# A quantised network's LayerNorm and transposes moved into the cosine attention before it, and a PSUM copy moved from DVE to ACT

## The chip, the cores and the metric

The kernel runs as one program on all 8 cores of one Trainium2 chip. Its time is the device time of the slowest core, in microseconds (us). Each core has TensorE (PE), VectorE (DVE), ScalarE (ACT), GpSimd (POOL) and SyncE (SP); SP issues the DMAs. On-chip memory is SBUF (128 partitions) and PSUM (eight banks of 512 fp32 a partition).

## The reference, cut to what matters

Eight layers run one after another over x (64 x 128 x 128, fp32), each with a residual: cross-attention, feed-forward, and so on four times. The change touches the third and the fourth. The third is a cosine attention (16 heads of 64, keys and queries of unit length, no softmax) over a context of 77 tokens, with a LayerNorm and an mlp of 512 with an exact gelu inside. The fourth:

```python
def quantize_w8_per(w, axis):
    amax = jnp.clip(jnp.max(jnp.abs(w), axis=axis, keepdims=True), 1e-08, None)
    scale = 127.0 / amax
    ...
def quantize_a16(x):
    amax = jnp.clip(jnp.max(jnp.abs(x)), 1e-08, None)
    scale = 32767.0 / amax
    ...
hidden = gelu(quantize_a16(layernorm(x)) @ quantize_w8_per(W_in, 0) + b_in)
out = quantize_a16(hidden) @ quantize_w8_per(W_out, 1) + b_out
x = x + tanh(g_ffn[1]) * out
```

The scale of quantize_a16 is one number over the whole tensor, all 64 batches. So nothing can be multiplied before the normalised x of every batch has been looked at, and a second such point lies behind the gelu. Every core therefore does the first three layers and this one up to the gelu for all 64 batches, and the rest for its own eight (the last two groups of its order of batches).

## The kernel before, in words

A *group* is four batches (T = 4 tiles of 128 x 128); there are k.NG = 16, of which the last k.OWN = 2 are the core's own. x stays in SBUF (k.x). Each engine runs a program of its own, written out by hand in the order in which it executes, and the engines meet at semaphores: a wait at the head of an engine's queue holds everything behind it. Stages follow each other (k.begin waits until DVE has ended the stage before).

**LayerNorm.** ln_stats (DVE, four bn_stats, a pause, four bn_aggr), ln_rstd (POOL, two operations over 128 x 4), ln_apply (DVE, four tensor_scalar, L241), ln_transpose (PE, four transposes, L249). Their semaphores count groups in the order of all stages, which ln_first gives.

**CosineAttention.** Body of a group: four blocks b = 0..3, one batch each. Every block also makes the projections of the block after it ("ahead"). PE's order in a block: project keys (L1595 to L1597, six products), attend of the block before (L1643), key_value (L1609), project values, through_wo (L1624), project queries, turn_queries (L1633). The mlp of the group before is spread over blocks 1 to 3 (L1653, L1661, L1668), the context and input of the group after are turned in block 2 (L1562, L1570). ACT squares (L1735, L1739), copies (L1744, L1749, L1761, L1767) and takes square roots (L1755); the gelu (L1782) is in block 3 and brings two table loads a group. DVE sums the squares (L1932), inverts (L1940, L1944), scales the values (L1952), and copies the 128x1024 product of through_wo, *the matrix*, from PSUM to SBUF (L1960, copy_matrix). It also splits the turned context and input into a high and a low part (parts: L1923, L1925), the queries' at the end of block 2, and does the sums, norm_sums and residual (L1967 to L1999) of the group before. POOL makes the queries unit (L1863, 128x1024) in every block.

PE's projection of queries for the next group's block 0, in block 3, needs the queries' parts. PE's key projection of a block needs the matrix of the block before last copied, attend the matrix and the turned queries (L1761), and turn_queries the values.

**QuantFfn.** DVE prepares both weights (17 links, L2172 to L2191), then for each of the 16 groups norm: statistics of the next group, ln_apply, and the largest value (L2204). PE turns each normalised group, ACT copies it (L2138) to an area for all of them. Then one maximum over partitions on POOL (L2162), the scale, and a loop over 16 groups: integers (DVE, L2221 and L2224, one group ahead), up (PE, L2106, four products into four banks), gelu (ACT, L2145, four), largest hidden value (DVE, L2230). Then a second maximum, and the down products for the own groups.

## Time and profile before

| | us |
|---|---|
| median of 3 runs (2149.64 to 2150.73) | 2150.71 |
| the profiled execution, its own time | 2155.93 |
| its span, slowest core (core 4) | 2154.1 |
| spans of the eight cores | 2133.8 to 2154.1 |
| PE busy / weight loads busy | 1917.2 / 1465.3 |
| DVE / ACT / POOL busy | 1442.2 / 1054.7 / 628.1 |

Busy time is the time in which an engine has an instruction in hand. Matmuls overlap, so PE's busy time is no measure of its load. An idle time stands in brackets with the one that ended it. "issue" is time in which an engine waited for nothing that the profile shows.

### The profile page before, as it was taken

The numbers are of one execution on the slowest core, as the hardware profiler recorded it, in microseconds if no ns is written. First come the engines' busy times: TensorE is split into PE (matmuls) and PEld (weight loads), VectorE is DVE, ScalarE is ACT, GpSimd is POOL, SyncE is SP. The second block draws the span as 40 slices with busy tenths as digits, with TensorE's granted clock in tenths as the row PEclk, the third lists the DMA queues.
The fourth block names the chain that finished last, engine by engine and source line by source line (L and its number), as shares of the span: only waits on it lengthen the run. The fifth ranks groups of instructions, "written<-read, shape, count | busy, mean of one in ns | idle before, by whom it ended". The sixth has DMA issues, their size and how long they took to land.

```text
span 2154.1 us, 48057 instructions; the slowest of 8 cores (2133.8 to 2154.1 us)
## 1 busy us (share of the span) xinstructions
PE 1917.2 (89%) x19508; PEld 1465.3 (68%) x19508; DVE 1442.2 (67%) x3669; ACT 1054.7 (49%) x1595; POOL 628.1 (29%) x650
## 2 busy tenths in 40 slices
PE   6999999879999997999999999999953959578699
PEld 3666666668888885777777777777732336365498
DVE  3777776566666547777777777777638768548444
ACT  2555555434344424666666666666621724324221
POOL 2112211035545453233322223322203026253100
PEclk9999999979999998999999999999975975585599
DMA  6000000054453520000000000000010000210100
GB/s 197 9 9 9 9 12 6 3 129 93 94 107 80 113 47 13 5 4 4 5 7 5 4 5 4 5 5 1 1 40 0 0 18 1 69 42 1 39 1 11
DMA packets 33026, 64.86 MB, mean 30 GB/s; under 512 B 5465, under 2 KB 11464, under 8 KB 32040
## 3 DMA queue, kind: packets, MB, share of 16 engines
q1 hardware_dynamic: 31712, 61.43, 11.4%
q8 instruction: 156, 2.56, 0.5%
q14 instruction: 62, 0.51, 0.1%
q10 hardware_dynamic: 1096, 0.37, 0.1%
HBM read 60.70 MB, written 1.08 MB: 29 GB/s over the span
## 4 chain that ended last, share of the span: by engine, by line
PE 53%; DVE 14%; ACT 6%; issue 4%; POOL 2%; DMA 0%; DVEq 0%; SPq 0%; POOLq 0%; ACTq 0%
PE psum L1237 6%; PE psum L1215 3%; PE psum L1217 3%; PE psum L1643 3%; PE psum L1216 3%; PE psum L1661 3%; PE psum L1595 3%; PE psum L2387 3%; PE psum L1597 3%; PE psum L1596 3%; PE psum L1609 2%; PE psum L793 2%; PE psum L1624 2%; PE psum L2106 2%; PE psum L1633 2%
## 5 line engine op out<-in xcount | busy, mean ns | idle before, releaser
L1863 POOL TENSOR_TENSOR sb_arena<-sb_arena 128x1024 f32<-128x1024 f32 x64 | 122.7, 1917 | 462.4 <-DVE sb_arena L1944 462.4
L1316 POOL TENSOR_TENSOR sb_arena<-sb_arena 128x512 f32<-128x512 f32 x144 | 186.0, 1301 | 211.1 <-DVE sb_arena L1428 133.1
L1428 DVE TENSOR_TENSOR sb_arena<-sb_arena,psum 128x512 f32<-128x512 f32 x160 | 108.4, 685 | 163.7 <-PE psum L1217 114.3
L1932 DVE TENSOR_REDUCE sb_arena<-sb_arena 77x16 f32<-77x1024 f32 (+1 forms) x128 | 154.0, 1203 | 51.0 <-ACT sb_arena L1739 31.2
L1291 ACT ACTIVATE sb_arena<-psum 128x512 f32<-128x512 f32 x160 | 95.7, 598 | 188.5 <-PE psum L1217 185.5
L1595 PE MATMUL psum<-sb_rounded 128*77 128x512 f32 (+1 forms) x384 | 181.8, 474 | 5.6 <-DVE sb_rounded L1925 3.9
L1237 PEld LDWEIGHTS psum<-sb_f_down,sb_arena 128*128 128x128 f32 x1280 | 165.8, 191 | 16.1 <-POOL sb_arena L1316 4.2
L531 ACT ACTIVATE sb_arena<-psum 77x1024 f32<-77x1024 f32 x128 | 130.9, 1024 | 93.5 <-PE psum L418 93.5
L1237 PE MATMUL psum<-sb_f_down,sb_arena 128*128 128x128 f32 x1280 | 168.9, 275 | 0.5 <-POOL sb_arena L1316 0.4
L1596 PE MATMUL psum<-sb_rounded 128*77 128x512 f32 (+1 forms) x384 | 152.3, 397 | 0.0
L1597 PE MATMUL psum<-sb_rounded 128*77 128x512 f32 (+1 forms) x384 | 152.1, 396 | 0.0
L233 POOL TENSOR_TENSOR sb_ln_ve<-sb_ln_mom,sb_eps 128x4 f32<-128x4 f32 x72 | 15.1, 210 | 431.9 <-DVE sb_ln_mom L227 431.9
L1215 PE MATMUL psum<-sb_rounded 128*128 128x512 f32 x320 | 140.6, 439 | 0.0
L1643 PEld LDWEIGHTS psum<-sb_arena 128*128 128x128 f32 x1024 | 122.5, 191 | 16.1 <-issue 10.4
L1643 PE MATMUL psum<-sb_arena 128*128 128x128 f32 x1024 | 126.1, 276 | 2.5 <-ACT sb_arena L1761 1.2
L1217 PE MATMUL psum<-sb_rounded 128*128 128x512 f32 x320 | 128.0, 400 | 0.0
L616 DVE TENSOR_REDUCE sb_arena<-psum 128x8 f32<-128x616 f32 x128 | 101.3, 792 | 38.6 <-PE psum L398 38.6
L1216 PE MATMUL psum<-sb_rounded 128*128 128x512 f32 x320 | 127.2, 397 | 0.0
L249 PE MATMUL psum<-sb_ident,sb_arena 128*128 128x128 f32 x224 | 48.7, 357 | 78.9 <-DVE sb_arena L241 75.9
L241 DVE TENSOR_SCALAR sb_arena<-sb_x,sb_ln_mom,sb_ln_rstd 128x128 f32<-128x128 f32 x288 | 103.7, 444 | 17.8 <-POOL sb_ln_rstd L235 17.8
L398 PE MATMUL psum<-sb_arena 32*128 32x308 f32 x512 | 104.7, 484 | 6.2 <-DVE sb_arena L616 6.2
L1739 ACT ACTIVATE sb_arena<-psum 128x1024 f32<-128x1024 f32 x64 | 65.4, 1022 | 82.9 <-PE psum L1597 82.9
(284 smaller groups left out, 4539.8 us busy)
## 6 DMA issues: line engine op xcount, KB each, us to landing
sb_arena<-f_spread SPq DMA_DIRECT2D x32, 1024.0 KB
sb_arena<-f_spread SPq DMA_DIRECT2D x2, 2048.0 KB
sb_arena<-in_ctx_T_dram SPq DMA_DIRECT2D x20, 154.0 KB, 2.2
sb_arena<-in_ctx_tok_dram SPq DMA_DIRECT2D x16, 154.0 KB
sb_x<-in_x_dram SPq DMA_DIRECT2D x2, 1216.0 KB, 16.2
sb_x_wide<-in_f_w_dram SPq DMA_DIRECT2D x1, 2048.0 KB, 8.1
sb_arena<-in_f_w_dram SPq DMA_DIRECT2D x4, 512.0 KB, 5.3
sb_x<-in_x_dram SPq DMA_DIRECT2D x1, 1152.0 KB, 11.6
```

The costliest lines, as they stand in the source:

```text
L531: act.activation(a.pT[m % 2][:, 2 * hf:2 * hf + 2, :], k.psum[0:S, a.ST[2 * hf]:a.ST[2 * hf] + 2, :], ACT.Exp).then_inc(s["exp"], 1)
L1215: pe.matmul(out, high, f.xh[g.u], start=True, stop=False)
L1216: pe.matmul(out, high, f.xl[g.u], start=False, stop=False)
L1217: return pe.matmul(out, low, f.xh[g.u], start=False, stop=True)
L1237: last = pe.matmul(k.bank(f.Y)[:, t * P:(t + 1) * P], f.h[c % f.ring][:, t * P:(t + 1) * P], w.down[:, c, :], start=(c == 0 and t == 0), s ...
L1316: pool.tensor_tensor(f.h[c % f.ring], f.prod[c % 2], f.spread[g.u][:, c, :], ALU.mult).then_inc(s["h"], 1)
L1595: pe.matmul(bank, high[:, own], w_high[:, cols], start=True, stop=False)
L1596: pe.matmul(bank, high[:, own], w_low[:, cols], start=False, stop=False)
L1597: last = pe.matmul(bank, low[:, own], w_high[:, cols], start=False, stop=True)
L1643: last = pe.matmul(k.bank(f.O)[:, b * P:(b + 1) * P], f.qts[:, p, :], f.ms[:, p, :], start=(p == 0), stop=(p == f.pairs - 1))
L1863: pool.tensor_tensor(q, q, f.inv[1].unsqueeze(2).broadcast_to([P, HEADS, f.hd]), ALU.mult).then_inc(s["qn"], 1)
L1932: dve.tensor_reduce(f.ss[j][0:n], f.sq[j][0:n].rearrange("p (h d) -> p h d", h=HEADS), AX, ALU.add).then_inc(s["ss" + e], 1)
```

## The change

1. **LayerNorm, turning and largest value of the quantised network** run for groups 0 to 14 inside the attention, spread over three groups' time: in the body of group n, DVE takes the statistics of group n-2 at block 2 and normalises it at block 3 (in place, into k.x, for groups 0 to 13); POOL's rstd for it is at block 2; PE turns group n-3 at block 0 (turn_finished, into the MISC bank), ACT copies it back into k.x (copy_finished), DVE takes its largest value at block 1. Group 14's part is done in the attention's tail, group 15 and the turns of 14 and 15 stay in the quantised network. x of groups 0 to 13 isn't read again after that, as each core goes on with its own two groups.
2. **The weights' quantisation** runs one step a group, at block 1 (prepare).
3. **The matrix** is copied by ACT: in a block behind the square root of the keys' norms and an mlp copy or the gelu, ahead of the context copy and the squares of the queries.
4. **The queries' parts** (parts(.., "q")) move from the end of block 2 to block 3, behind the square sums of the keys.
5. **integers** runs two groups ahead in the loop of gelus.
6. Semaphore orders follow (order_x1, order_f1), and buffers of the quantised network that are written during the attention lie above the attention's.

```diff
+    def order_x1(k, n):
+        return k.ln_first("xattn1") + n + max(0, n - 3)
+    def order_f1(k, n):
+        return k.ln_first("xattn1") + min(k.NG, n + 4) + n
... CosineAttention.pe
+        def turn_finished(g):
+            pe.wait_ge(k.s_xn, k.order_f1(g.n) + 1)
+            pe.wait_ge(s["fin"], g.n + 2)
+            for t in range(T):
+                last = pe.transpose(misc[:, t * P:(t + 1) * P], g.tile(k.x, t), k.ident[:])
+            last.then_inc(k.s_xT, 1)
...
+                if b == 0 and g.n > 2:
+                    turn_finished(g.back(3))
                 turn_queries(g, b, more)
...
         attend(k.last(f.stage), T - 1)
+        turn_finished(k.last(f.stage).back(2))
... CosineAttention.act
+        def copy_matrix(g, b):
+            m = g.n * T + b
+            act.wait_ge(s["mm"], m + 1)
+            wait(act, s["out"], m)
+            act.activation(f.ms.rearrange("p a b -> p (a b)"), f.slot(0), ACT.Copy).then_inc(s["ms"], 1)
+        def copy_finished(g):
+            act.wait_ge(k.s_xT, k.order_f1(g.n) + 1)
+            act.activation(g.tiles(k.x).rearrange("p t d -> p (t d)"), misc, ACT.Copy).then_inc(f.quant.s["xnT"], 1)
...
                 if b == 3 and has_prev:
                     gelu(g.prev())
+                copy_matrix(g, b)
                 if b == 1 and has_prev:
                     mlp(g.prev(), 1)
...
+                if b == 0 and g.n > 2:
+                    copy_finished(g.back(3))
... CosineAttention.pool
+                if b == 2 and g.n > 1:
+                    k.ln_rstd(pool, g.back(2), k.order_f1(g.n - 2))
... CosineAttention.dve
                 if more:
                     square_sums(*ahead, "k")
+                if b == 3 and has_next:
+                    parts(g.next(), "q")
+                if b == 1 and g.n > 2:
+                    f.quant.largest_turned(dve, g.back(3))
+                if more:
                     inverse_norms(*ahead, "k")
                     values(*ahead)
-                copy_matrix(g, b)
                 if b == 0 and has_prev:
                     sums(g.prev())
...
+                if b == 1:
+                    f.quant.prepare(dve, g)
+                if b == 3 and g.n > 1:
+                    f.quant.norm_finished(dve, g.back(2))
                 if more:
                     inverse_norms(*ahead, "q")
-                if b == 2 and has_next:
-                    parts(g.next(), "q")
+                if b == 2 and g.n > 1:
+                    dve.wait_ge(s["fin"], g.n - 1)
+                    k.ln_stats(dve, g.back(2), k.order_f1(g.n - 2))
...
         k.over_groups(f.stage, body)
+        beforelast = k.last(f.stage).prev()
+        dve.wait_ge(s["fin"], beforelast.n + 1)
+        k.ln_stats(dve, beforelast, k.order_f1(beforelast.n))
         sums(k.last(f.stage))
         norm_sums(k.last(f.stage))
+        f.quant.norm_finished(dve, beforelast)
+        f.quant.largest_normed(dve, beforelast)
+        f.quant.largest_turned(dve, beforelast.prev())
         residual(k.last(f.stage), last=True)
... QuantFfn, new functions
+    def norm_finished(f, dve, g):
+        k, u = f.k, g.u
+        dve.wait_ge(k.s_rstd, k.order_f1(g.n) + 1)
+        for t in range(T):
+            last = dve.tensor_scalar(f.normed(g)[:, t, :], g.tile(k.x, t), k.mom[u][:, t, 0:1], k.rstd[u][:, t:t + 1],
+                                     ALU.subtract, ALU.mult)
+        last.then_inc(k.s_xn, 1)
+    def largest_turned(f, dve, g):
+        dve.wait_ge(f.s["xnT"], g.n + 1)
+        dve.tensor_reduce(f.columns(f.amax_x, g, 1), f.turned(g), AX, ALU.max,
+                          apply_absolute_value=True).then_inc(f.s["amax"], 1)
+    def prepare(f, dve, g):
+        k, s, n, gate = f.k, f.s, g.n, f.k.tanh_g[:, 5:6]
+        wait(dve, s["link"], n)
+        if n < 7:
+            f.quantise(dve, n, f.win, f.win_amax, f.win_scale, f.win_step).then_inc(s["link"], 1)
+        elif n < 14:
+            f.quantise(dve, n - 7, f.wout, f.wout_amax, f.wout_scale, f.wout_step).then_inc(s["link"], 1)
...
... QuantFfn.dve
         def norm(g):
-            N = g.n
-            if N == 0:
-                k.ln_stats(dve, g, L0)
-            if N + 1 < g.count:
-                k.ln_stats(dve, g.next(), L0 + N + 1)
-            wait(dve, k.s_xT, L0 + N - 1)
-            wait(dve, s["amax"], N - 1)
-            k.ln_apply(dve, g, L0 + N, f.xn)
...
+            k.ln_stats(dve, g, k.order_f1(g.n))
+            k.ln_apply(dve, g, k.order_f1(g.n), f.xn)
+            f.largest_normed(dve, g)
...
         def largest_hidden(g, has_prev, has_next):
-            if has_next:
-                integers(g.next())
+            if k.two_ahead(g):
+                integers(g.next().next())
...
         k.weights_in(dve, f.stage)
-        prepare()
-        k.over_groups(f.stage, lambda g, has_prev, has_next: norm(g))
+        dve.wait_ge(s["link"], f.PREP)
+        norm(k.last(f.stage))
...
         integers(k.first(f.stage))
+        integers(k.first(f.stage).next())
```

## Rows read from the trace of the kernel before

**Rows 1.** which core is slowest; its span and mean granted TensorE clock

```profile
core 4: 2154.1 us, clock 0.908
```

**Rows 2.** busy time and (x instructions) by engine, PE PEld DVE ACT POOL, one group

```profile
927.28:974.59 47.31, 46.73 (x476) 35.78 (x477) 36.62 (x85) 31.61 (x43) 13.65 (x14) 1.00 0.02 5
```

**Rows 3.** chain of waits through one group: start us, length us, engine, written tile, line

```profile
949.70 0.46 ACT sb_arena L1739
...
954.13 2.28 DVE sb_rounded L1925
956.41 1.14 DVE sb_arena L1932
...
960.92 1.00 ACT sb_arena L1739
...
972.12 1.23 DVE sb_arena L1952
...
973.40 1.09 PE psum L1633 x8
...
974.62 0.42 PE psum L1595
```

**Rows 4.** the same chain, PE's own pieces in the half before

```profile
933.26 0.44 PE psum L1653 x4
...
938.10 0.87 PE psum L1633 x8
...
940.06 0.23 PE psum L1595
...
941.46 1.78 PE psum L1643 x16
```

**Rows 5.** the quantised network up to its first up-product, columns as in rows 2, PEclk

```profile
1608.54:1669.24 60.70, 18.56 (x69) 12.22 (x69) 54.48 (x258) 10.15 (x17) 19.85 (x33) 0.50 0.10 35
```

**Rows 6.** instructions in order of time, start us, length us, the quantised network's first part

```profile
1616.13 0.87 DVE L222 BATCH_NORM_STATS2 sb_ln_stats<-sb_x 128x6 f32<-128x128 f32 x4
...
1620.11 0.69 DVE L2204 TENSOR_REDUCE sb_arena<-sb_arena 128x1 f32<-128x512 f32 x1
...
1623.02 0.69 DVE L2204 TENSOR_REDUCE sb_arena<-sb_arena 128x1 f32<-128x512 f32 x1
...
1663.41 0.17 DVE L2209 TENSOR_REDUCE sb_arena<-sb_arena 128x1 f32<-128x16 f32 x1
...
1667.02 0.38 POOL L2162 PARTITION_ALL_REDUCE sb_arena<-sb_arena  x1 [5.74 <-issue]
...
1669.24 9.28 PE L2106 MATMUL psum<-sb_arena 128*128 128x512 f32 x16 [5.35 <-DVE sb_arena L2224]
```

**Rows 7.** the same view, the loop of gelus

```profile
1679.37 2.29 DVE L2230 TENSOR_REDUCE sb_arena<-sb_arena 128x1 f32<-128x2048 f32 x1 [0.29 <-ACT sb_arena L2145]
...
1680.30 6.79 ACT L2145 ACTIVATE sb_arena<-psum,sb_f_bin,sb_arena 128x512 f32<-128x512 f32 x8 [0.96 <-PE psum L2106]
...
1681.57 0.48 DVE L2221 TENSOR_SCALAR sb_arena<-sb_arena 128x512 f32<-128x512 f32 x1
```

**Rows 8.** the same view, the end of the attention

```profile
1578.74 0.69 DVE L1967 TENSOR_TENSOR sb_arena<-psum,sb_x_bo 128x512 f32<-128x512 f32 x1
...
1606.10 0.75 DVE L1993 SCALAR_TENSOR_TENSOR sb_arena<-sb_arena,sb_tanh_g,sb_x_b 128x512 f32<-128x512 f32 x1 [22.09 <-PE psum L1668]
```

**Rows 9.** groups by line and shape: busy us, mean ns, idle before and its releaser

```profile
L1960 DVE COPY sb_arena<-psum 128x1024 f32<-128x1024 f32 x64 | 77.6, 1213 | 5.2 <-PE psum L1624 3.6
...
L1749 ACT ACTIVATE sb_arena<-psum 128x1024 f32<-128x1024 f32 x64 | 65.6, 1025 | 0.0
```

**Rows 10.** order of time: the split of the queries, alone and beside POOL

```profile
825.90 0.69 DVE L1925 TENSOR_TENSOR sb_rounded<-sb_arena,sb_rounded 128x512 fp32r<-128x512 f32 x1
...
953.96 1.90 POOL L1863 TENSOR_TENSOR sb_arena<-sb_arena 128x1024 f32<-128x1024 f32 x1 [9.61 <-DVE sb_arena L1944]
...
954.13 2.28 DVE L1925 TENSOR_TENSOR sb_rounded<-sb_arena,sb_rounded 128x512 fp32r<-128x512 f32 x1
```

More of the change, by code:

```diff
@@ L1651, in mlp @@
                 wait(pe, s["fin"], N)
+                wait(pe, f.quant.s["xnT"], N - 1)
                 for t in range(T):
@@ L1827, in act @@
         k.over_groups(f.stage, body)
+        copy_finished(k.last(f.stage).back(2))
         for step in range(f.mc + 1):
@@ L1878, in pool @@
         k.over_groups(f.stage, body)
+        k.ln_rstd(pool, k.last(f.stage).prev(), k.order_f1(k.NG - 2))
         rstd2(k.last(f.stage))
@@ L1954, in values @@
                               f.inv[0][0:S].unsqueeze(2).broadcast_to([S, HEADS, f.hd]), ALU.mult).then_inc(s["vs"], 1)
-        def copy_matrix(g, b):
-            m = g.n * T + b
-            dve.wait_ge(s["mm"], m + 1)
-            wait(dve, s["out"], m)
-            dve.tensor_copy(f.ms.rearrange("p a b -> p (a b)"), f.slot(0)).then_inc(s["ms"], 1)
         def sums(g):
@@ L2074, in buffers @@
         k = f.k
+        assert k.OWN == 2
+        xn = k.cut(T, P)
+        f.win_amax, f.win_scale, f.win_step = k.cut(f.fc), k.cut(f.fc), k.cut(f.fc)
+        f.wout_amax, f.wout_scale, f.wout_step = k.cut(f.fc), k.cut(f.fc), k.cut(f.fc)
+        f.amax_x = k.cut(k.NG)
+        kept = k.at
         k.fresh()
-        NB = k.NG * T
-        f.xnT = k.cut(NB * P)
-        f.xn = k.two(T, P)
+        f.xn, f.own = [xn, k.cut(T, P)], k.two(TILE)
         f.hid = k.two(f.fc * TILE)
@@ L2081, in buffers @@
         f.w = k.cut(f.fc * P)
-        f.win_amax, f.win_scale, f.win_step = k.cut(f.fc), k.cut(f.fc), k.cut(f.fc)
-        f.wout_amax, f.wout_scale, f.wout_step = k.cut(f.fc), k.cut(f.fc), k.cut(f.fc)
         f.hid_scale = k.cut(f.fc)
-        f.amax_x, f.amax_h = k.cut(k.NG), k.cut(k.NG)
+        f.amax_h = k.cut(k.NG)
         f.max_x, f.max_h, f.all_x, f.all_h = k.cut(1), k.cut(1), k.cut(1), k.cut(1)
         f.inv, f.scale_x, f.scale_h = k.cut(1), k.cut(1), k.cut(1)
+        assert k.at <= f.above
@@ new lines, in buffers, with normed, turned @@
+        k.at = kept
+    def normed(f, g):
+        return g.tiles(f.k.x) if g.n < f.k.NG - f.k.OWN else f.xn[g.u]
+    def turned(f, g):
+        return g.tiles(f.k.x).rearrange("p t d -> p (t d)") if g.n < f.k.NG - f.k.OWN else f.own[g.u]
+    def norm_finished(f, dve, g):
[5 more added lines that the diff above has]
+        last.then_inc(k.s_xn, 1)
@@ new lines, in quantise @@
+    def quantise(f, dve, step, w, amax, scale, out):
+        if step == 0:
+            return dve.tensor_reduce(amax, w[:], AX, ALU.max, apply_absolute_value=True)
+        if step == 1:
+            return dve.tensor_scalar(amax, amax, 1e-8, None, ALU.max)
+        if step == 2:
+            return dve.reciprocal(scale, amax)
+        if step == 3:
+            return dve.tensor_scalar(scale, scale, 127.0, None, ALU.mult)
+        if step == 4:
+            return dve.tensor_scalar(out, amax, 1.0 / 127.0, None, ALU.mult)
+        if step == 5:
+            for c in range(f.fc):
+                last = dve.tensor_scalar(w[:, c, :], w[:, c, :], scale[:, c:c + 1], MAGIC, ALU.mult, ALU.add)
+            return last
+        return dve.tensor_scalar(w[:], w[:], MAGIC, None, ALU.subtract)
@@ new lines, in prepare @@
+    def prepare(f, dve, g):
[5 more added lines that the diff above has]
+            f.quantise(dve, n - 7, f.wout, f.wout_amax, f.wout_scale, f.wout_step).then_inc(s["link"], 1)
+        elif n == 14:
+            for c in range(f.fc):
+                last = dve.tensor_scalar(f.wout[:, c, :], f.wout[:, c, :], f.wout_step[:, c:c + 1], None, ALU.mult)
+            last.then_inc(s["link"], 1)
+        elif n == 15:
+            dve.tensor_scalar(f.wout[:], f.wout[:], gate, None, ALU.mult)
+            dve.tensor_scalar(f.bout[:], f.bout[:], gate, None, ALU.mult).then_inc(s["link"], 1)
@@ L2093, in pe @@
         k, s = f.k, f.s
-        L0 = k.ln_first(f.stage)
-        def turn(g, has_prev, has_next):
-            wait(pe, s["xnT"], g.n - 1)
-            k.ln_transpose(pe, g, L0 + g.n, f.xn, f.TURN[g.u])
         def up(g):
@@ L2105, in up @@
                 wait(pe, s["gelu"], m - len(f.H) + 1)
-                pe.matmul(k.bank(f.H[c]), f.w[:, c * P:(c + 1) * P], f.columns(f.xnT, g, TILE),
+                pe.matmul(k.bank(f.H[c]), f.w[:, c * P:(c + 1) * P], f.turned(g),
                           start=True, stop=True).then_inc(s["up"], 1)
@@ L2124, in pe @@
         last.then_inc(s["win_mm"], 1)
-        k.over_groups(f.stage, turn)
+        for g in (k.last(f.stage).prev(), k.last(f.stage)):
+            k.ln_transpose(pe, g, k.order_f1(g.n), f.xn, f.TURN[g.u])
         pe.wait_ge(s["win"], 1)
@@ L2150, in act @@
         act.activation(f.w, k.bank(f.H[0]), ACT.Copy).then_inc(s["win"], 1)
-        k.over_groups(f.stage, copy_turned)
+        for g in (k.last(f.stage).prev(), k.last(f.stage)):
+            act.wait_ge(k.s_xT, k.order_f1(g.n) + 1)
+            act.activation(f.turned(g), k.bank(f.TURN[g.u]), ACT.Copy).then_inc(s["xnT"], 1)
         k.weights_in(act, f.stage)
@@ L2574, in flamingo @@
         x1.buffers()
-        quant = QuantFfn(k)
+        quant = x1.quant = QuantFfn(k)
+        quant.above = k.at
         quant.buffers()
```

62 lines of the change are left out of this document (18 added, 44 removed).

## The prediction

> **What bounds the kernel now.** I read the cores first: core 4 is the slowest, its span is 2154.1 us [rows 1]. The change touches one stretch, so I cut that one out. The cosine attention runs from about 830 to 1577 us in sixteen groups, one every 47.3 us; the quantised network follows until 1751 us.
>
> The reader is to see two things. In one group of the attention PE counts as busy 46.7 of 47.3 us, DVE 36.6 and ACT 31.6 [rows 2]. But the chain of waits says something else [rows 3]: up to 949.70 it runs through PE, and from 949.70 to 973.40 it runs through ACT and DVE, and PE's row for turning the queries (L1633) starts only when DVE has scaled the values (L1952). So half of the period, 23.7 us, is set by a chain of ACT and DVE steps, and PE only just keeps up beside it. What PE needs by itself I add from its own pieces in the chain: eight transposes 0.87, a projection of six products 0.23 to 0.24 each [rows 4]. For 949.68 to 973.40 that is: input transposes 0.44, queries turned 0.87, keys projected 1.40, attend 1.78, key-value 1.08, values 1.55, wo 1.03, queries projected 1.60, turned 0.87, last mlp step 3.65, then again 1.40, 1.78, 1.08, 1.55, 1.03, 1.60, together 22.7 us. So PE loses 1.0 us here; in the other half it loses about 0.5 (L1633 takes 1.09 for 0.87, then 0.13 of issue, then 0.42 for 0.24 [rows 3, 4]).
>
> In the quantised network DVE sets the time: 54.5 of the 60.7 us between its first instruction and PE's first up-product, with PE at a granted clock of 0.50 [rows 5]. There DVE quantises weights, then normalises sixteen groups one after another [rows 6].
>
> **The sum, part by part.**
>
> *1. The loop of normalisations goes: a gain.* Before, the network starts at 1608.54; weights are prepared up to 1616.13; the groups take 2.91 us each (largest value at 1620.11, next at 1623.02); the last of them ends just before L2209 at 1663.41; the first up-product starts at 1669.24 [rows 6]. That is 60.70 us. Afterwards the weights are ready (sixteen steps, one in each group of the attention) and only group 15 is left. From its statistics to the end of its largest value: 1616.13 to 1620.80, the shape of group 0 before, so 4.67 us. Behind it the tail is the same: from L2209 at 1663.41 to PE at 1669.24, 5.83 us. With a step of 0.03 between them, 10.5 us, a gain of 50.2 us. POOL's partition reduction starts 3.4 us after L2209 has ended [rows 6]; if that is time counted from POOL's last small operation (5.74 us of issue) and not from DVE's, it comes to the same within 0.3 us, since both lie close together afterwards too. The turns of groups 14 and 15 and the transposes of the weights run on PE and ACT inside those 10.5 us.
>
> *2. Integers two groups ahead: a gain.* In the loop of gelus ACT does eight in 6.79 us and then waits 0.96 for PE, seven times, because the shift of group g+1 sits behind DVE's reduce of g-1 [rows 7]. Two ahead, the integers are there. DVE's own cycle is 0.48 + 0.43 for the two steps of the integers, 0.08 between them and 2.20 for the reduce (1679.37 to 1681.57), 3.2 us for a group against ACT's 3.40, so ACT sets the pace: 7 x 0.96 = 6.7 us. If DVE were late after all it would be 0 to 4; I take 6.7, since the margin of 0.2 is from rows of the same loop.
>
> *3. One LayerNorm statistic ahead of the last sums: a cost.* At the end of the attention DVE now takes group 14's statistics (1.17 us as at 1616.13 to 1617.34) before the sums of group 15, which followed the last update of x at once (1578.74) [rows 8]. Everything up to 1608.5 hangs on them: +1.2. POOL's two operations for them lie beside DVE's sums; group 14's normalisation, both largest values, and group 13's turn (PE waits for fin 15 there) and copy lie beside the last mlp, where DVE idles 22 us. With that cover gone they would cost 2.5 us.
>
> *4. Inside the attention, per group.* Taken from DVE: four copies of the matrix, 1.21 each [rows 9]. Added to DVE: statistics 1.2, four scalings 1.1 (L241), a reduce over 128x512 0.7, one step of preparation 0.2 to 0.9. DVE ends 1 to 1.5 us under its 36.6. Added to ACT: four copies of about 1.02 (L1749 and L1761 have that shape from PSUM [rows 9]) and one of 0.60, giving 36.3 of 47.3. Added to PE: four transposes, 0.44 [rows 4], from group 3 on, 13 times, in a place where it is bound. No DMA moves.
>
> What matters is the chain [rows 3]. Walked again from L1739 at 949.70, taken as zero: nothing changes until the inverse norms end at 4.1. Then stood the split of the queries into a high and a low part (L1923 and, 2.28 long, L1925), up to 6.7, where the square sums start at 956.41. Now come the statistics, 1.15, and the square sums of the keys start at 5.3. The chain goes on through the square root, the table load and the gelu 1.4 us earlier; behind the gelu ACT now has the copy of the matrix, 0.91 in its own pace, so the next L1739 starts 0.5 earlier (10.7 instead of 11.2). The normalisation of g-2 on DVE fits into its wait for the next square root (it waits 2.1 us there). So the chain reaches L1633 at 23.2 instead of 23.7, and PE, with its four transposes added, arrives at 22.7 + 0.44 = 23.1. Half two: -0.5.
>
> The split itself moves behind those square sums and must be ready for PE's projection at 958.06. It would start at about 956.2 and take 0.36 + 0.69: the same instruction takes 0.69 at 825.90, and 2.28 at 954.13, where POOL's 128x1024 product runs from 953.96 to 955.86 [rows 10]. At the new place that product is over. It ends at 957.3, 0.8 early.
>
> The Trainium skill (SBUF — State Buffer, the section on two separate sides) has the rule for this: a DVE instruction with two SBUF inputs and a GpSimd instruction that reads SBUF exclude each other, and the one that comes second blocks fully. By it 2.28 is a wait and the sum is the one below; with 2.28 as the instruction's own length the sum would be that of rival A. Of the two rows [rows 10] the trace agrees with the rule.
>
> In half one the copies leave no wait: in the first three blocks ACT is free when wo ends, and the projection that follows it on PE takes 1.6 us before ACT needs its result. Only in block 2 does ACT's copy of the turned context now wait behind the matrix copy, until 949.65, where PE wanted it at 949.5: at most +0.2. The 0.5 that PE lost behind the late L1633 and behind DVE's late matrix copy goes. Half one: -0.4.
>
> So a full group gains 0.9, its period goes to 46.4. Groups 3 to 14: 12 x 0.9 = 10.8; groups 1 and 2, without the added transposes, 1.2 each; groups 0 and 15 nothing. Together 13 us. Bounds: at best all of PE's 1.5 us goes in 14 groups, 21, less 13 x 0.44 = 5.7, so 15; at worst nothing goes and the transposes come on top, +6.
>
> Sum: -50.2 - 6.7 + 1.2 - 13 = -68.7. The profiled execution took 2155.93 (1.8 around its span); the median shown is 2150.71. Against the median: 2082.
>
> **The rivals.**
>
> *A. The attention gains nothing (-50).* PE was busy 98.8% of a group [rows 2], and four transposes are added to it. If the busy share is right and my small losses are the cost of filling the array, the period grows by 0.44: +5.7 instead of -13, and the sum is -50: 2101. The same comes out if the split of the queries stays at 2.28 at its new place: it then ends at 958.9, PE waits 0.8 in 14 groups, which eats 11 of the 13. Against it: the chain leaves PE for 23.7 us, and PE's pieces have shorter twins in the same group.
>
> By the Trainium skill (Trainium Kernel Development and Optimization, Performance Expectations) the matmul's busy time is a bad measure and the weight loads are a good one. They are busy 35.8 of 47.3 us [rows 2], which speaks for my reading.
>
> *B. Slower.* ACT's matrix copy waits for wo in order, and squares, turned queries and queries stand behind it. If each of the 64 copies pushed its 1.02 us into PE, the attention would grow by 65 us: -50.2 - 6.7 + 1.2 + 65 + 5.7 = +15, 2166. It decides from the point where ACT has no gap between the end of wo and the end of the projection; the 1.6 us there speak against it, and only block 3, behind the gelu, has no such gap, and there I have counted the copy.
>
> *C. The network's loop stays as it was,* since the integers were not what ACT waited for: 6.7 less, 2089.
>
> *D. The deferred work does not fit.* If statistics, scalings or the reduce of g-3 delay the inverse norms by 1 us in each group, 14 us are lost: -55, 2096.
>
> **How the numbers follow.** Forecast 0.56, A 0.22, B 0.03, C 0.08, D 0.11. The range must hold eight in ten: forecast with its own spread (2078 to 2088, from 15 to 9 us in the attention), C and D and part of A, so 2074 to 2102. Within 0.2% is about what a measurement of this kernel cannot tell from no change; only part of B could fall there: same 0.01, slower 0.03, faster 0.96.
>
> **What would show it.** In the profile after: from the last update of x in the attention to the first up-product 10 to 11 us instead of 61; gelus without the 0.96; the period of a group 46.4 instead of 47.3; the 128x512 split near 0.7; PE's wait on the gelu (L1668) gone; no new wait of PE on an ACT copy above 0.2. Wrong would be: a period of 47.3 or more, the split still at 2.28, or PE waiting for the matrix.

## The result, and the profile after

The changed kernel takes 2091.72 us (median), the kernel before 2150.71: a ratio of 0.9722, 95% interval 0.9702 to 0.9743, 59.0 us less. 68.7 us less had been forecast (2082; range 2074 to 2102). The direction and the range held; the point was 9.7 us too low. (Medians, here and below, leave out executions in which the cores of one die ran at a lower clock.)

The two profiled executions took 2155.93 and 2091.98 us, 64.0 less. I cut both traces at the same events on all eight cores: the start of the attention's first copy on ACT, of the last update of x in the attention, of the first up-product, the last gelu, and the last update of x in the quantised network. Each length is from start to start, read to 0.1 us.

| stage (median of 8 cores, us) | before | after | difference | forecast |
|---|---|---|---|---|
| attention's start to its last update of x | 795.8 | 786.0 | -9.8 | -11.8 |
| last update of x to first up-product | 61.6 | 14.3 | -47.3 | -50.2 |
| first up-product to last gelu | 63.4 | 57.4 | -6.0 | -6.7 |
| last gelu to last update of x | 17.9 | 17.6 | -0.3 | 0 |

On the slowest cores (4 before, 6 after) these are -10.6, -46.7, -5.6 and 0.0, together -62.9: 5.8 us short of the sum, 3.5 of them in the network's start. The stages that the change doesn't touch make up 1.1 (start -2.1, end +1.0; among the cores of one execution the start varies by 13 us and the end by 12). The rest is the base: the profiled execution of before was 5.2 us above its median, that of after 0.3. So 5.8 - 1.1 + 5.0 gives the 9.7.

The network's start in the kernel after, core 6, in order of time (start us, length us, engine, line, operation, written<-read; in brackets the idle time ahead of it and what ended it):

```profile
1595.65 0.35 SPq L2384 DMA_DIRECT2D sb_x_wide<-in_f_w_dram  x1
...
1595.87 0.87 DVE L225 BATCH_NORM_STATS2 sb_ln_stats<-sb_x 128x6 f32<-128x128 f32 x4 [0.31 <-DVEq L2032]
...
1597.59 1.01 POOL L238 TENSOR_TENSOR sb_ln_rstd<-sb_ln_ve,sb_minus_half 128x4 f32<-128x4 f32 x1
...
1599.78 0.69 DVE L2163 TENSOR_REDUCE sb_arena<-sb_arena 128x1 f32<-128x512 f32 x1
...
1600.50 0.17 DVE L2279 TENSOR_REDUCE sb_arena<-sb_arena 128x1 f32<-128x16 f32 x1
...
1607.62 0.38 POOL L2265 PARTITION_ALL_REDUCE sb_arena<-sb_arena  x1 [9.03 <-issue]
1608.03 0.15 DVE L2281 TENSOR_SCALAR sb_arena<-sb_arena 128x1 f32<-128x1 f32 x1 [7.36 <-POOL sb_arena L2265]
...
1609.84 1.19 PE L2212 MATMUL psum<-sb_x,sb_arena 128*128 128x512 f32 x1 [8.92 <-DVE sb_x L2294]
```

Of the 14.2 us from 1595.65 to the first up-product DVE waits 7.4 for POOL's reduction (L2265), whose operand had been ready since 1600.67. Before, POOL started it 5.74 us after its last small operation [rows 6]; here 9.03. The first line is new beside it: the 2 MB load of a weight of the last stage, issued by SP when the attention ends. Before, it was issued then too, but the reduction came 58 us later.

Two rows that the order of time leaves out show where this idle time starts. They are configurations of POOL, listed with the lines that they serve (duration in ns least/median/most, start of the first and of the last):

```profile
L2265 POOLq MODIFY_POOL_CONFIG  x2: 11/11/11, 1598.6 to 1598.6; - x2
```

They stand at the end of POOL's last ordinary operation (L238, 1597.59 to 1598.60), 2.1 us before the operand is there.

One group of the attention after, core 6, the chain of waits (start, length, engine, tile, line):

```profile
943.71 1.08 PE psum L1634 x32
944.84 0.90 issue
945.74 0.61 ACT sb_arena L1743
946.39 0.66 PE psum L1580 x4
947.05 0.87 PE psum L1643 x8
...
956.41 0.87 PE psum L1643 x8
957.28 3.57 PE psum L1686 x32
...
962.26 1.78 PE psum L1653 x16
964.04 1.08 PE psum L1619 x32
...
969.30 0.44 PE psum L1661 x4
969.74 0.87 PE psum L1643 x8
```

The 23.7 us of ACT and DVE in [rows 3] are gone from the chain; only the context's copy (L1743, behind the matrix copy) still stands in it, and PE idles 0.05 us a group for it, all that it idles there (0.62 before; nine groups of core 6). L1643 (L1633 before) takes 0.87 instead of 1.09. The split and POOL's product beside it, in order of time:

```profile
950.65 1.90 POOL L1896 TENSOR_TENSOR sb_arena<-sb_arena 128x1024 f32<-128x1024 f32 x1 [10.38 <-DVE sb_arena L1980]
...
953.12 0.69 DVE L1961 TENSOR_TENSOR sb_rounded<-sb_arena,sb_rounded 128x512 fp32r<-128x512 f32 x1
```

It is 0.69 long at its new place, 2.28 at the old [rows 10].

The trace of before has one group in which the two met the other way round. Its body is the fifth of the attention; these are its rows on core 6:

```profile
1044.01 0.69 DVE L1925 TENSOR_TENSOR sb_rounded<-sb_arena,sb_rounded 128x512 fp32r<-128x512 f32 x1
...
1044.15 2.32 POOL L1863 TENSOR_TENSOR sb_arena<-sb_arena 128x1024 f32<-128x1024 f32 x1 [9.93 <-DVE sb_arena L1944]
```

Here POOL starts 0.3 us later than in the other groups, so the split, at its old place, starts 0.14 us ahead of POOL's product. It takes 0.69, the product 2.32 instead of 1.90, and the distance between the two updates of x around it is 46.20 us instead of 47.34. All eight cores show this in the same group.

The period of a group is 46.47 us against 47.33 before, and the gelu loop advances by 3.43 us a group (L2300 at 1620.55 and 1623.98), where two groups took 6.79 + 0.96 [rows 7].

### The profile page after: what moved, and what is told of

It reads as the page before. It is cut to its first block, busy times and chain, and to the rows that moved or that the text cites. A ratio compares the mean times of both kernels' runs of the same rounds, so it can differ in the third digit from the quotient of the medians.

```text
span 2090.1 us, 48042 instructions; the slowest of 8 cores (2067.6 to 2090.1 us)
## 1 busy us (share of the span) xinstructions
PE 1890.7 (90%) x19508; PEld 1457.1 (70%) x19508; DVE 1341.2 (64%) x3605; ACT 1111.9 (53%) x1659; POOL 637.3 (30%) x650
## 3 DMA queue, kind: packets, MB, share of 16 engines
q1 hardware_dynamic: 31712, 61.43, 11.8%
## 4 chain that ended last, share of the span: by engine, by line
PE 66%; DVE 6%; issue 3%; ACT 2%; POOL 2%; DMA 1%; SPq 0%; DVEq 0%; POOLq 0%; ACTq 0%
PE psum L1247 7%; PE psum L1653 5%; PE psum L1605 4%; PE psum L1607 4%; PE psum L1606 4%; PE psum L1225 3%; PE psum L1227 3%; PE psum L1226 3%; PE psum L1679 3%; PE psum L1619 3%; PE psum L1634 3%; PE psum L2212 3%; PE psum L2458 3%; PE psum L1686 3%; PE psum L1643 3%
## 5 line engine op out<-in xcount | busy, mean ns | idle before, releaser
L1968 DVE TENSOR_REDUCE sb_arena<-sb_arena 77x16 f32<-77x1024 f32 (+1 forms) x128 | 154.3, 1205 | 71.1 <-ACT sb_arena L1759 50.2
L236 POOL TENSOR_TENSOR sb_ln_ve<-sb_ln_mom,sb_eps 128x4 f32<-128x4 f32 x72 | 20.6, 287 | 408.5 <-DVE sb_ln_mom L230 408.5
L1653 PEld LDWEIGHTS psum<-sb_arena 128*128 128x128 f32 x1024 | 121.4, 191 | 14.2 <-issue 10.4
L244 DVE TENSOR_SCALAR sb_arena<-sb_x,sb_ln_mom,sb_ln_rstd 128x128 f32<-128x128 f32 x228 | 87.5, 473 | 19.8 <-POOL sb_ln_rstd L238 19.8
L1988 DVE TENSOR_TENSOR sb_arena<-psum,sb_arena 77x1024 f32<-77x1024 f32 x64 | 78.1, 1221 | 24.4 <-PE psum L1607 19.8
L1605 PEld LDWEIGHTS psum<-sb_rounded 128*77 128x77 f32 (+1 forms) x384 | 61.5, 160 | 40.9 <-issue 19.4
```

What stands on the lines that cost most here:

```text
L1605: pe.matmul(bank, high[:, own], w_high[:, cols], start=True, stop=False)
L1653: last = pe.matmul(k.bank(f.O)[:, b * P:(b + 1) * P], f.qts[:, p, :], f.ms[:, p, :], start=(p == 0), stop=(p == f.pairs - 1))
L1968: dve.tensor_reduce(f.ss[j][0:n], f.sq[j][0:n].rearrange("p (h d) -> p h d", h=HEADS), AX, ALU.add).then_inc(s["ss" + e], 1)
```

## The experiments

All runs share two measures: the stage lengths of the table, as medians of the eight cores, and the period of a group in the attention (the median distance between its updates of x on cores 0 and 6).

### The network's start: what stretches the reduction

**The 2 MB load waits until the scale is known.**

```diff
-    def load(f, sp):
+    def load(f, sp, started):
         wait(sp, k.s_stage, k.ORDER.index("xattn1") + 1)
+        sp.wait_ge(started, 4)     # quant.s["scale_x"]
```

> The changed kernel, with one wait more on the SP queue: the 2 MB load of f3_w2, which in the changed kernel is issued at the moment the quantised network starts, waits until the input's scale is known, so the DMA engines are idle while GpSimd prepares its first reduction over partitions. Theory 1 (collision): that preparation starts after GpSimd's last small operation (the power on line 238), takes 5.75 us when the DMA engines are free, as in the kernel before, and was stretched to 6.9 to 10.3 us by the load. Then the idle time before the reduction is 5.7 to 5.8 us on all eight cores, the last residual to first up product is 11.6 to 11.7 us on all of them (now 12.9 to 16.3), and the program gains 2 to 4 us, the load being hidden beside the up products. Theory 2: the stretch comes from elsewhere (the order of the stage, something in GpSimd itself), and the idle time stays between 6.9 and 10.3 us, the stage between 12.9 and 16.3.

Core 6 of this run, POOL and SP in order of time:

```profile
1600.68 1.01 POOL L238 TENSOR_TENSOR sb_ln_rstd<-sb_ln_ve,sb_minus_half 128x4 f32<-128x4 f32 x1
...
1607.46 0.38 POOL L2265 PARTITION_ALL_REDUCE sb_arena<-sb_arena  x1 [5.77 <-issue]
...
1608.62 0.35 SPq L2385 DMA_DIRECT2D sb_x_wide<-in_f_w_dram  x1
```

The idle time ahead of the reduction is 5.54 to 5.94 us on the eight cores (6.91 to 10.34 in the changed kernel), and the stage is 11.5 to 11.9 us on all of them (12.9 to 16.3). Both are a little wider than expected, and far from the stretched values. The load was the cause of the stretch. It need not be running when the stretched wait ends: in the changed kernel its last packet had ended 1.7 to 5.3 us before the reduction started, on core 6 at 1604.35. The DMA engines moved nothing between 1601.5 and 1607.5 us on core 6, so the undisturbed 5.7 us aren't explained by a transfer that the trace records; why a load stretches them stays open. The time of the whole, 2091.0 in its one run, says nothing at this size.

**A spare reduction, to pay the preparation early.** Two places: ahead of the attention, and behind its last use of POOL.

```diff
+        pool.partition_all_reduce(f.quant.early, k.eps[:, 0:1], P, bass.bass_isa.ReduceOp.max)
         k.begin(pool, f.stage)
         inputs(k.first(f.stage))
```

> The changed kernel with one more reduction over partitions on GpSimd, of a constant into a spare column, issued before the cosine attention starts; its result is used by nobody. Theory 1 (once per program): GpSimd's preparation of 5.75 us is paid at the first reduction only. It is paid beside the end of the first network, and the reduction of the network's input starts as soon as its operand is there (0.1 us after line 2279's maximum instead of 7.1): the last residual to first up product falls to about 8 us on all cores, and the program gains 5 to 8 us. Theory 2 (at every turn from ordinary operations to reductions): the stage stays at 12.9 to 16.3 us, and only the early reduction's own cost is added, at most 5.75 us if nothing hides it.

```diff
         k.ln_rstd(pool, k.last(f.stage).prev(), k.order_f1(k.NG - 2))
         rstd2(k.last(f.stage))
+        pool.partition_all_reduce(f.quant.early, k.eps[:, 0:1], P, bass.bass_isa.ReduceOp.max)
```

> As the run with the early reduction, but the spare reduction stands behind the attention's last use of GpSimd (line 1890's power of the last group), in some 26 us in which GpSimd has nothing to do; only the two small operations on lines 236 and 238 come between it and the reduction that counts. Theory 1 (once per program): last residual to first up product about 8 us, as there. Theory 2 (at every turn): the two small operations undo the preparation, and the stage stays at 12.9 to 16.3 us. Theory 3 (the preparation lasts for a while, or over a few operations only): 8 us here, 12.9 to 16.3 in the other run.

The early one, core 6, POOL in order of time:

```profile
797.26 1.28 POOL L1326 TENSOR_TENSOR sb_arena<-sb_arena 128x512 f32<-128x512 f32 x1 [0.99 <-DVE sb_arena L1438]
804.17 0.38 POOL L1909 PARTITION_ALL_REDUCE sb_arena<-sb_eps  x1 [5.63 <-DVE sb_ln_mom L230]
811.99 0.19 POOL L236 TENSOR_TENSOR sb_ln_ve<-sb_ln_mom,sb_eps 128x4 f32<-128x4 f32 x1 [7.44 <-issue]
```

The other, core 6, POOL in order of time:

```profile
1569.76 1.01 POOL L1890 TENSOR_TENSOR sb_arena<-sb_arena,sb_minus_half 128x4 f32<-128x4 f32 x1
1576.47 0.38 POOL L1916 PARTITION_ALL_REDUCE sb_arena<-sb_eps  x1 [5.71 <-issue]
...
1597.05 1.06 POOL L238 TENSOR_TENSOR sb_ln_rstd<-sb_ln_ve,sb_minus_half 128x4 f32<-128x4 f32 x1
1605.76 0.38 POOL L2267 PARTITION_ALL_REDUCE sb_arena<-sb_arena  x1 [7.66 <-issue]
```

Both fail in the same way: the reduction that counts still waits 6.8 to 11.1 us (early) and 7.7 to 11.1 us (tail), the stage stays at 12.8 to 17.1 us. Two ordinary operations in between are enough to make POOL prepare again. And the way back costs too: 7.4 us from the early reduction to the next ordinary operation (6.7 to 7.4 on the eight cores), where the attention was waiting for it (794.0 us instead of 786.0). The way back has its own two rows, right at the end of the early reduction:

```profile
L236 POOLq MODIFY_POOL_CONFIG  x2: 82/82/83, 804.5 to 804.5; - x2
```

My expectation had at most 5.75 us for that and no price for the way back.

The Trainium skill (GPSIMD Engine Reference, Instruction dispatch) has a load of code of about 6 us at the first call of a freshly loaded function, counted from MODIFY_POOL_CONFIG and without an instruction of its own in the profile. The undisturbed 5.5 to 6.3 us here agree in size and in where they start; in these runs such a wait came at each turn from ordinary operations to a reduction, grew beside a load, and came on the way back too. That it is a load of code, no run here shows.

**No turn where it hurts.** The root of the last group's variance goes to ACT and DVE, so that nothing ordinary stands on POOL between the spare reduction in the tail and the one that counts (a square root of a constant ahead of it and a gelu behind it bring ACT's tables in time).

```diff
-        k.ln_rstd(pool, k.last(f.stage), k.order_f1(k.NG - 1))
         pool.wait_ge(s["max_x"], 1)
...
+        dve.tensor_scalar(k.ve[g.u][:, :], k.mom[g.u][:, :, 1], EPS, None, ALU.add).then_inc(k.s_ve, 1)
+        dve.wait_ge(s["link"], 17)
+        dve.reciprocal(k.rstd[g.u][:, :], root).then_inc(k.s_rstd, 1)
...
+        act.activation(f.root, k.ve[k.last(f.stage).u][:, :], ACT.Sqrt).then_inc(s["link"], 1)
```

> The changed kernel with two parts more. The reciprocal root of the last group's variance, in the network's start, is taken by VectorE (sum, reciprocal) and ScalarE (square root), so GpSimd does no ordinary operation between the attention and its first reduction over partitions; and a spare reduction, whose result nobody uses, stands behind the attention's last use of GpSimd, where GpSimd and the DMA engines are free for 26 us. The two runs with a spare reduction left the preparation where it was, ahead of the reduction that counts, when ordinary operations came between. Theory 1 (the preparation is paid at each turn from ordinary operations to a reduction, and only there): the spare one pays it, the next reduction starts 0.1 to 0.2 us after VectorE's maximum of line 2279 instead of 7.1, and last residual to first up product is 7.8 to 8.6 us on all cores instead of 12.9 to 16.3; the program gains 5 to 8 us. Theory 2 (the preparation comes with each reduction after a pause): 12.9 to 16.3 us, or 9.4 if it overlaps.

Core 6, in order of time:

```profile
1589.16 0.17 DVE L243 TENSOR_SCALAR sb_ln_ve<-sb_ln_mom 128x4 f32<-128x4 f32 x1
1589.37 0.21 ACT L2262 ACTIVATE sb_arena<-sb_ln_ve 128x4 f32<-128x4 f32 x1 [8.79 <-DVE sb_ln_ve L243]
...
1589.61 0.18 DVE L245 RECIPROCAL sb_ln_rstd<-sb_arena 128x4 f32<-128x4 f32 x1 [0.27 <-ACT sb_arena L2262]
...
1591.69 0.17 DVE L2293 TENSOR_REDUCE sb_arena<-sb_arena 128x1 f32<-128x16 f32 x1
1592.04 0.35 POOL L2278 PARTITION_ALL_REDUCE sb_arena<-sb_arena  x1 [22.77 <-DVE sb_arena L2293]
```

The reduction starts 0.2 us after its operand, no configuration row stands ahead of it, and the stage is 7.4 us on every core: 6.9 less than in the changed kernel, and 0.4 under my lower end, since ACT's root (0.6 us from the sum to the reciprocal's end) is shorter than POOL's two operations (1.3). The 2 MB load is issued at the old moment here and does no harm. Theory 1 stands. Whether the spare reduction is needed at all is open: with nothing ordinary ahead of it on POOL, the one that counts might have been prepared in the tail by itself. That wasn't run.

### The attention: which part moved the period

**Both parts alone, in the kernel before.**

```diff
-                copy_matrix(g, b)                 # DVE's body
+                copy_matrix(g, b)                 # ACT's body, behind the gelu
...
+                if b == 3 and has_next:
+                    parts(g.next(), "q")          # behind square_sums(*ahead, "k")
-                if b == 2 and has_next:
-                    parts(g.next(), "q")
```

> The kernel before with only two parts of the change: ScalarE instead of VectorE copies the 128x1024 matrix, and the split of the next group's queries stands in block 3 instead of at the end of block 2. Nothing of the quantised network is moved. Theory 1 (the whole gain of the attention is these two, the deferred work is free): the period of a group is 46.4 to 46.5 us, as in the changed kernel (47.33 before), and the attention's stage, without the 1.2 to 1.4 us of group 14's statistics in the tail, is 784.4 to 784.9 us against 795.6 before and 786.0 in the changed kernel. The stages behind stay as before (61.6 us to the first up product, 62.9 to 63.6 to the last gelu), and the program gains 11 us: about 2140. Theory 2 (the deferred work costs part of the gain): the period is 0.2 us or more below 46.47. Theory 3 (the deferred work had broken up something, and gives part of the gain): the period is over 46.6.

Period 46.47, stage 784.5 us, and 61.5 to the first up-product; the ratio to the kernel before is 0.9954 (0.9938 to 0.9970). Theory 1 by its numbers.

**The split alone, in the kernel before** (only the last four lines of that diff).

> The kernel before, with the split of the next group's queries moved from the end of block 2 to block 3 behind the keys' square sums, and nothing else: VectorE still copies the matrix. Theory (the split's place is the whole gain of the attention, the copy's engine nothing, as the changed kernel with the copy back on VectorE suggests: 46.50 us a group against 46.47): the period is 46.4 to 46.5 us, the attention's stage 784 to 785 us, as with both parts. Rival (the copy had to leave VectorE for the split's move to pay in the kernel before): the period stays above 47.0, the stage above 792.

Period 46.20, stage 781.0 us. Better than both parts together, which neither theory had: in the kernel before, ACT's copy costs 0.27 us a group. The run takes the collision with POOL's product and the place in DVE's order away together; the one group of before with the split first tells them apart. There the split stands at its old place, is 0.69 long, and the group takes the same 46.20, with PE alone in its chain of waits. So the 1.6 us of the collision account for the 1.13 us a group that the kernel before lost; this rests on one group, alike on eight cores, and not on a run of its own.

**Undoing parts in the changed kernel.** The copy back on DVE (the copy's lines of the diff above, reversed):

> The changed kernel with the copy of the 128x1024 matrix back on VectorE; the split of queries stays in block 3 and the deferred work stays. It tells what the copy's change of engine is worth. Theory 1 (the copy was most of the 0.87 us): the period is 47.2 us or more, the attention's stage 797 or more. Theory 2 (the split's move was most of it): the period is 46.5 to 46.8 us, the stage 786 to 791.

Period 46.50, stage 785.4 us (786.0 with ACT's copy): theory 2, the copy's engine gives nothing. The split back at the end of block 2 (the split's lines, reversed):

> The changed kernel with the split of the next group's queries back at the end of block 2, ahead of the deferred statistics; the matrix stays on ScalarE. Theory 1 (the split, 2.28 us there beside GpSimd's product and 0.69 in block 3, was most of the 0.87 us): it takes 2.2 to 2.3 us again, the period is 47.2 us or more, the attention's stage 797 or more. Theory 2 (the copy's engine was most of it, and with it VectorE has time for the long split): the split takes 2.2 to 2.3 us, the period is 46.5 to 46.8 us. Theory 3: without VectorE's copy the split no longer meets GpSimd's product, takes 0.7 us, and nothing changes.

Period 49.11, stage 821.2 us: theory 1, and 35 us more than with the split in block 3; the split is 2.28 us long again. The period grows by 2.64, more than the split's whole length, so here its place, with the statistics behind it, counts beside its length. And both back, so that only the deferred work is inside:

> The changed kernel with the matrix copied by VectorE again and the split of queries at the end of block 2 again: only the normalisation, the turning, the maxima and the weights' preparation are inside the attention. Theory 1 (VectorE had enough free time: 36.6 busy of 47.3 us): the period stays 47.3 us, and the attention's stage is 795.6 plus the 1.4 us of the tail, 797. Theory 2 (VectorE's work bounds the group where it stands, as the chain of waits of before, with VectorE's copy and split on it, suggests): a part of the 2.9 us of a group's deferred operations on VectorE (statistics 1.2, normalisation 1.1, maximum 0.6) is added to each period: 47.6 to 50.2 us, the stage 801 to 840 us.

Period 48.79, stage 816.1 us: theory 2. The chain of waits of this run, core 6, shows where it comes from:

```profile
950.12 2.28 DVE sb_rounded L1954
952.40 0.78 DVE sb_ln_stats L225 x4
953.32 0.28 DVE sb_ln_mom L230 x3
953.60 1.11 DVE sb_arena L1961
954.97 0.80 ACT L1806
...
960.93 1.28 ACT L1775
962.93 0.72 DVE sb_ln_stats L225 x4
```

The long split, the deferred statistics behind it (1.2 us) and the keys' square sums (L1961) stand in a row, and the gelu and its table loads behind them.

Together (period in us):

| | split at the end of block 2 | split in block 3 |
|---|---|---|
| DVE copies, nothing deferred | 47.33 (before) | 46.20 |
| ACT copies, nothing deferred | not run | 46.47 |
| DVE copies, deferred work inside | 48.79 | 46.50 |
| ACT copies, deferred work inside | 49.11 | 46.47 (after) |

Busy time of PE in 500 us of the attention (columns: stretch, length, busy time and instructions of PE, PEld, DVE, ACT, POOL, then granted clock), with the split alone:

```profile
900.00:1400.00 500.00, 498.85 (x5143) 388.96 (x5139) 384.97 (x915) 340.65 (x453) 147.79 (x153) 1.00 0.02 5
```

with the split and ACT's copy:

```profile
900.00:1400.00 500.00, 496.97 (x5120) 384.29 (x5120) 334.33 (x870) 380.63 (x495) 148.19 (x153) 1.00 0.02 5
```

and in the changed kernel:

```profile
900.00:1400.00 500.00, 499.29 (x5167) 389.66 (x5168) 357.69 (x1027) 385.28 (x505) 168.24 (x173) 1.00 0.02 5
```

With the split alone PE is busy 99.8% of the time, and its chain of waits holds PE and nothing else: 46.2 us is what PE needs. The deferred turn on PE brings it to 46.5 (0.44 us of transposes, of which 0.27 to 0.30 show). ACT's copy, with nothing deferred, leaves PE waiting again (99.4%): that run's chain of waits goes through ACT and DVE from 945.71 to 962.21 us, with the copy behind the gelu in it, and is 46.47 us long, by chance just what PE needs once the turn is in. So the copy is free in the changed kernel, and worth nothing there.

### The tail and the loop of gelus

**Group 14's statistics behind the last sums.**

```diff
+        sums(k.last(f.stage))
         dve.wait_ge(s["fin"], beforelast.n + 1)
         k.ln_stats(dve, beforelast, k.order_f1(beforelast.n))
-        sums(k.last(f.stage))
         norm_sums(k.last(f.stage))
```

> The changed kernel, with the statistics of group 14 (five operations on VectorE, 1.2 us) behind the last group's sums and their statistics instead of ahead of them; the two small operations on GpSimd change places likewise. Theory: those 1.2 us stood in the attention's last chain; attention to last residual falls from 786.0 by 1.1 to 1.2 us on every core, to 784.8, and the network's start doesn't get longer. Rival: the chain waits for something else by then (GpSimd, or TensorE's turn of group 13), or the postponed statistics delay the normalisation of group 14, which is paid back in the stage behind: attention's 786.0 stays, or the 1.2 us reappear between last residual and first up product.

Attention 784.6 us, 1.4 less; the network's start is 14.7 (13.1 to 16.2), within the spread of the stretched reduction. The theory holds, and the term stands.

**Integers one group ahead again.**

```diff
-            if k.two_ahead(g):
-                integers(g.next().next())
+            if has_next:
+                integers(g.next())
```

> The changed kernel with the quantised network's integers prepared one group ahead, as in the kernel before, instead of two. Theory (the wait of ScalarE on TensorE between two groups of gelus, 0.96 us seven times in the trace of before, came from it): from the first up product to the last gelu 62.9 to 63.6 us again instead of 56.7 to 58.3, with 0.9 to 1.0 us of ScalarE's idle time seven times; the program 6 us slower than the changed kernel, 2098. Rival (the shorter loop comes from the place of the turned inputs in x instead of a buffer of its own): it stays at 57 to 58.

Core 6, ACT in order of time:

```profile
1622.02 6.79 ACT L2247 ACTIVATE sb_arena<-psum,sb_f_bin,sb_arena 128x512 f32<-128x512 f32 x8 [0.96 <-PE psum L2212]
1629.77 6.79 ACT L2247 ACTIVATE sb_arena<-psum,sb_f_bin,sb_arena 128x512 f32<-128x512 f32 x8 [0.96 <-PE psum L2212]
```

The wait of [rows 7] is back, and the stage is 63.3 us (57.4). The program's one time, 2092.2, didn't show these 6 us beside what the outer stages vary; the stage does.

### The repairs together

No turn on POOL, the load behind the scale, group 14's statistics behind the sums.

> The changed kernel with the three repairs together: GpSimd prepares its reductions in the attention's tail and does no ordinary operation after it (spare reduction, root on ScalarE), the 2 MB load of f3_w2 waits for the input's scale, and group 14's statistics stand behind the last group's sums. Theory: attention 784.6 us (786.0 in the changed kernel), last residual to first up product 8.0 us (14.3), the rest as there: 7.7 us less than the changed kernel, a median of 2084, a ratio to the kernel before of 0.969. Rival: the parts don't add up (the spare reduction's preparation falls into the tail's chain, or the load moves its cost into the up products), and the gain over the changed kernel is under 4 us.

Attention 784.8 us, 7.4 us to the first up-product on every core, the rest as in the changed kernel. Median 2079.13 us, a ratio to the kernel before of 0.9656 (0.9635 to 0.9677), below the changed kernel's interval (0.9702 to 0.9743). The theory holds for the stages: they give 8.1 us. The ratio of 0.969 that it named lies just above the interval; by the ratios the repairs bring 0.7%, 14 us with about 6 of uncertainty, so 8 is within it.

## Why the prediction was right or wrong

**1. The network's start: direction right, size 3 us off.** The loop and the weights' preparation went as worked out: from the statistics of group 15 to the end of its largest value the trace has 4.60 us (1595.87 to 1600.47; forecast 4.67). What failed is "behind it the tail is the same ... 5.83 us". It was 9.34 on core 6. The prediction saw both readings of POOL's 5.74 us of issue, and the one counted from POOL's last operation is right, as the spare reductions and the configuration rows show; but it priced it as fixed. The late load shows the missing step: the change brings the reduction under a transfer that SP issues at the stage's start, and with the transfer moved the stage is 11.7 us in the table's measure, against a forecast of 61.6 - 50.2 = 11.4. The prediction had written "no DMA moves" for the attention, where that was so; for the network it asked which instructions go, not what the removed 50 us had kept apart.

**2. Integers two ahead: right.** -6.0 against -6.7; undoing it alone gives 5.9 back. The loop advances by 3.43 us a group instead of 3.40 (15 x 0.03 = 0.5).

**3. The tail's statistics: right.** +1.2 forecast, 1.4 by the run without them.

**4. The attention: the period right (46.4 forecast, 46.47 measured), in part by luck; the sum 2 us too large, one reason wrong.** The measured periods of core 6 add up to a gain of 9.8 us between group 0's and group 14's updates of x. Twelve of the fourteen gain 0.7 to 1.0; groups 1 and 2, priced at 1.2, gained no more than the others, one period of before was 46.20 already, so that it lost 0.26, and the last lost 0.20. The period came out by two errors that nearly cancel. From the start of PE's input transposes to the third turning of the queries behind them, the half that [rows 3] lie in, before has 23.90 us, the split alone 22.95 and the changed kernel 23.17: -0.73, where -0.5 was forecast. The other half has 23.44, 23.27 and 23.32: -0.12, where -0.4 was forecast (medians of groups 4 to 11, core 6). In the first of these halves the forecast had ACT and DVE still set the time, at 23.2; in the changed kernel PE does. In the other PE had lost 0.17 to waits, not 0.5.

The split's step held in each number (2.28 to 0.69, no wait of PE on it), and with it the rule of the Trainium skill (SBUF — State Buffer, two separate sides) that was weighed there; the group of before with the split first shows the other order, with POOL's product the longer one. The copy's step was counted as part of the gain of the first half ("the 0.5 that PE lost ... behind DVE's late matrix copy goes"). The runs show that the split did all of it, 1.13 us a group, and that the copy's engine gave nothing. What the prediction did see was its price in the other half, behind the gelu on the chain.

**5. The base.** 5 us of the 9.7 lie in the distance between the one profiled execution of before and its median; the slowest core is the worst of eight whose outer stages vary by 12 to 13 us.

Rival A (nothing gained, 2101) fell. In [rows 2] PE idled only 0.58 us (47.31 less 46.73), and the split alone gave 1.13, so the busy time held over 0.5 us that PE didn't need. Its other price, the split at 2.28 in its new place, did not come up; the split at its old place, with the deferred work inside, cost 35 us in the attention, three times the 11 that A gave up. B (2166) fell: the copy's waits on ACT don't reach PE beyond L1743's. C fell with step 2. D fell in the changed kernel (46.47 with and without the deferred work), but only since the split had moved: with the split at its old place the deferred work costs 1.46 us a group, more than D's 1.0.

## What to carry to other kernels

When work is taken out of a stretch, ask what its length kept apart: a transfer issued at a stage's start, a preparation hidden behind the loop. When several small moves come together, run each alone: here one move of two instructions was the whole gain of the attention and what made room for the rest. Before such a run, look in the trace for a group that is shorter than its neighbours: one group of sixteen showed the gain, and its cause, in the kernel before. And an engine whose next kind of instruction needs a preparation should be turned to it in a pause and do nothing else until then.

## What the runs showed of the hardware

Undisturbed, POOL takes 5.5 to 6.3 us between an ordinary operation and a reduction over partitions, as "issue", with two MODIFY_POOL_CONFIG rows of 0.01 us at its start and nothing else; it begins at the end of the last ordinary operation, not when the operand is there. A second reduction with nothing ordinary in between starts 0.1 to 0.2 us behind its operand. The way back took 6.7 to 7.4 us. With a 2 MB load issued 2.9 us before it began, the way there took 6.8 to 11.1 us, another length on each core.

The split with two inputs in SBUF takes 2.28 us where it starts 0.17 us behind POOL's 128x1024 product (at 950.12 with the product from 949.95, in the run with the deferred work only), and 0.69 us behind its end. Where it starts 0.14 us ahead of the product it takes 0.69 too, and the product 2.32 instead of 1.90. Beside POOL's operations over 128x4 it also takes 0.69 (at 825.90 [rows 10] one of them, L1846, ran from 825.66 to 826.72).
